# Cross layers of a recommender on 8 cores: the products of the first two chunks fed by TensorE, layer 1's weights loaded between stores and pairs

**Profiler page.** One profiled execution on the slowest core, in us unless ns is written; L12 is line 12 of the kernel. 1 busy time (PEld: TensorE's weight loads), 2 busy tenths in 40 slices (PEclk: granted clock), 3 DMA queues, 4 the chain that ended last, 5 costly groups with the idle time before them and its releaser, 6 DMA issues.

```text
span 403.4 us, 5888 instructions; the slowest of 8 cores (399.1 to 403.4 us)
## 1 busy us (share of the span) xinstructions
PE 356.5 (88%) x2356; PEld 352.5 (87%) x2356; DVE 343.0 (85%) x234; ACT 218.1 (54%) x510; POOL 25.3 (6%) x29
## 2 busy tenths in 40 slices
PE   0055899689999999999998999999999999999982
PEld 0045899589999999999998999999999999999981
DVE  1233998899999999999999999999999999999720
ACT  1011558283656374738484736676675757566610
POOL 3775000000000000000000000000000000000000
PEclk9996699769999999999999999999999999999995
DMA  4458789987947457888848283989466473910000
GB/s 141 91 137 233 207 249 245 221 216 207 219 117 200 148 133 181 225 207 214 211 122 213 69 208 92 231 211 214 135 143 163 110 190 81 230 42 0 2 0 0
DMA packets 24067, 63.12 MB, mean 156 GB/s; under 512 B 7399, under 2 KB 12939, under 8 KB 23937
## 3 DMA queue, kind: packets, MB, share of 16 engines
q1 hardware_dynamic: 20725, 59.70, 58.5%
q10 hardware_dynamic: 2548, 2.74, 2.4%
q0 software_dynamic: 768, 0.32, 0.9%
HBM read 60.58 MB, written 2.17 MB: 156 GB/s over the span
## 4 chain that ended last, share of the span: by engine, by line
PE 67%; DVE 11%; DMA 10%; SPq 5%; issue 4%; POOL 1%; ACT 0%; DVEq 0%; ACTq 0%
PE mix L662 64%; DVE z L582 5%; DMA x_rows<-gathered 4%; DVE z_lo L596 4%; DMA hidden<-hidden_rows 4%; PE mix L677 2%; SPq L322 2%; DVE w_split L549 1%; SPq L288 1%; SPq L314 1%; DMA all_ids<-ids 1%; PE mix L708 1%; DMA gathered<-table,table_rows 1%; POOL gathered L421 1%; DVE copied L602 0%
## 5 line engine op out<-in xcount | busy, mean ns | idle before, releaser
L662 PE MATMUL mix<-w_split,z_hi 126*128 126x400 f32 (+2 forms) x1104 | 226.0, 355 | 24.7 <-issue 23.3
L662 PEld LDWEIGHTS mix<-w_split,z_hi 126*128 126x128 f32 (+2 forms) x1104 | 201.6, 194 | 25.2 <-issue 23.2
L443 ACT ACTIVATE z_hi<-z 126x1792 fp32r<-126x1792 f32 (+5 forms) x91 | 136.7, 1503 | 108.5 <-DVE z L582 101.1
L596 DVE TENSOR_TENSOR z_lo<-z,z_hi 126x1792 fp32r<-126x1792 f32 (+5 forms) x91 | 161.0, 1770 | 0.2 <-issue 0.2
L582 DVE TENSOR_TENSOR z<-fields,hidden 126x1792 f32<-126x1792 f32 (+3 forms) x81 | 144.6, 1785 | 10.0 <-PE mix L662 7.0
L662 PEld LDWEIGHTS mix<-w_split,z_lo 126*128 126x128 f32 (+2 forms) x1104 | 140.6, 197 | 12.0 <-DVE z_lo L596 8.0
L662 PE MATMUL mix<-w_split,z_lo 126*128 126x200 f32 (+2 forms) x1104 | 141.6, 279 | 9.2 <-DVE z_lo L596 5.6
L488 ACT ACTIVATE mix<-mix,bias 100x32 f32<-100x32 f32 x176 | 44.7, 255 | 0.0
L450 ACT ACTIVATE copied<-mix 128x400 f32<-128x400 f32 x24 | 12.1, 505 | 47.9 <-PE mix L662 32.2
L488 ACT ACTIVATION_READ_ACCUMULATOR mix<-mix,bias 100x1 f32 x176 | 35.9, 204 | 0.0
L582 DVE TENSOR_TENSOR z<-pairs,x_own 117x1792 f32<-117x1792 f32 (+2 forms) x10 | 16.5, 1647 | 14.2 <-DMA pairs<-x_rows 14.2
(11 more groups left out here) (21 smaller groups left out, 16.6 us busy)
## 6 DMA issues: line engine op xcount, KB each, us to landing
fields<-x_rows SPq DMA_DIRECT2D x16, 882.0 KB
fields<-x_rows SPq DMA_DIRECT2D x16, 756.0 KB
fields<-x_rows SPq DMA_DIRECT2D x16, 640.0 KB, 13.2
pairs<-x_rows SPq DMA_DIRECT2D x6, 819.0 KB
hidden<-hidden_rows SPq DMA_DIRECT2D x16, 252.0 KB
w_raw<-w SPq DMA_DIRECT2D x4, 689.1 KB
w_raw<-w SPq DMA_DIRECT2D x4, 590.6 KB
hidden<-hidden_rows SPq DMA_DIRECT2D x16, 128.0 KB, 11.0
```

The costliest lines, as they stand in the source:

```text
L443: act.activation(z_hi[k % Z_SLOTS][area(k)], z[k % Z_SLOTS][area(k)], ACT.Copy).then_inc(hi_made, 1)
L596: dve.tensor_tensor(z_lo[k % Z_SLOTS][area(k)], z[k % Z_SLOTS][area(k)], z_hi[k % Z_SLOTS][area(k)].bitcast(F32), ALU.subtract).then_inc(l ...
L662: mm = pe.matmul(place[:, b, 0:len(halves) * MIX], part[k % Z_SLOTS][rows, i, P * b:P * (b + 1)], w[layer][rows, halves[0]:halves[-1] + 1, ...
```

**Old kernel.**

- time, median of 3 runs: 410.01 us (406.7 to 430.26)
- profiled execution: its time, span of the slowest core: 405.25 us, 403.4 us
- TensorE busy: 356.5 us (88%)
- VectorE busy: 343.0 us (85%)
- ScalarE busy: 218.1 us (54%)
- moved by DMA: 63.12 MB, mean 156 GB/s

**Computes.**

```python
# e: the rows of 39 tables for 512 samples, (512, 39, 32), f32
def layers(x, W, b):                    # sizes 200, 200, 200
    hidden, finals = x, []
    for i in range(3):
        z = jnp.einsum('bmd,bnd->bmnd', x, hidden).reshape(B, -1, D)
        cur = relu(jnp.einsum('bcd,co->bod', z, W[i]) + b[i][None, :, None])
        if i < 2:
            hidden, direct = cur[:, :100], cur[:, 100:]
        else:
            direct = cur
        finals.append(direct)
    return jnp.sum(jnp.concatenate(finals, axis=1), axis=-1)
h = jnp.concatenate([layers(e, W, b), dense_ctx], axis=1)       # (512, 416)
h = relu(h @ W_top1 + b_top1); h = relu(h @ W_top2 + b_top2); y = h @ W_top3
```

**Patch.** Chunks 0 and 1 of layer 0 no longer go through DRAM for their products. Their gathered rows are copied inside SBUF to 39 partitions (x_fed) and split in two fp32r parts, and TensorE multiplies them with 0/1 matrices made of the identity (to_rows), which puts each of the 117 rows' own and partner field in PSUM. ScalarE copies the own rows out, and VectorE multiplies them with the partner rows out of PSUM, at most two tiles at a time. The stores of chunks 0 and 1 come after all pairs, for the later layers. The five pieces of layer 1's weights are loaded between the stores and the pairs of chunks 2 to 7, and split behind units 2, 3, 4, 6 and 8 instead of the last two of layer 0 and the first three of layer 1. All loads of weights and mirrored weights bring 128 rows, padded with zeros, where they brought 117 or 126. There are 4 slots of pairs where there were 5, and W0's second piece is folded and split after the first products.

```diff
 GRID_SLOTS = 2
-PAIR_SLOTS = 5
+PAIR_SLOTS = 4
...
+FED = 2
+WRAPPED = FIELDS + TURNS * PARTNER_TILES - 1
+OWN_ROWS = -1
+def selections(k):
+    p, first, count = UNITS[k]
+    layer, c = PASSES[p]
+    if layer > 0 or c >= FED:
+        return []
+    own = [(OWN_ROWS, 1)] if first == 0 else []
+    return own + [(first + i, min(2, count - i)) for i in range(0, count, 2)]
+SELECTIONS = [(k, start, count) for k in range(END_UNIT[FED - 1]) for start, count in selections(k)]
+PRODUCTS_OF = [max(1, sum(start != OWN_ROWS for start, _ in selections(k))) for k in range(len(UNITS))]
+PRODUCTS = [sum(PRODUCTS_OF[:k + 1]) for k in range(len(UNITS))]
+assert all(PASSES[p] == (0, p) for p in range(FED)) and FED >= 2
+SELECTED_BEHIND = {(0, 0): (5, 6), (0, 1): (7,), (1, 0): (8,), (1, 1): (9,)}
+FIRST_SELECTIONS = 5
+assert FED == 2 and END_UNIT[0] == 2 and len(SELECTIONS) == 2 * FIRST_SELECTIONS
...
-SPLIT_BEHIND = {FIRST_UNIT[PASS_OF[1, 0]] - 2 + n: FIRST_PIECE[1] + n for n in range(LAYER_PIECES)}
+SPLIT_BEHIND = {k: FIRST_PIECE[1] + n for n, k in enumerate((2, 3, 4, 6, 8))}
...
             mirror = sb(place, "mirror", [P, PARTNER_TILES, MIX])
+            x_fed = [sb(place, f"x_fed{c}", [P, CHUNK]) for c in range(FED)]
+            own_fed = [sb(place, f"own_fed{c}", [P, CHUNK]) for c in range(FED)]
+            x_split = sb(place, "x_split", [P, FED, 2, CHUNK], F32R)
+            wrapped = sb(place, "wrapped", [P, WRAPPED])
+            to_rows = sb(place, "to_rows", [P, 1 + PARTNER_TILES, PAIR_ROWS], F32R)
...
             layer, first, count = PIECES[n]
-            source = (w0, w1, w2)[layer][rows_of(layer, first), first:first + count]
-            engine.dma_start(piece_raw(n), source).then_inc(raw_loaded[n], 16)
+            engine.dma_start(raw[layer][:, LO, first:first + count], (w0, w1, w2)[layer][:, first:first + count]
+                             ).then_inc(raw_loaded[n], 16)
         def load_mirror(engine, n):
             _, first, count = PIECES[n]
-            engine.dma_start(mirror[0:PAIR_ROWS, first:first + count], w0_mirror[:, first:first + count]
+            engine.dma_start(mirror[:, first:first + count], w0_mirror[:, first:first + count]
                              ).then_inc(mirror_loaded[n], 16)
+        def selection(n):
+            _, _, count = SELECTIONS[n]
+            return top_mix[0:PAIR_ROWS, n % 2, 0:count * CHUNK]
...
         def _(sp):
+            def feed_x(c):
+                for q in range(GATHERS):
+                    if c == 0:
+                        sp.wait_ge(gathered_first[q], 16)
+                    elif q == 0:
+                        sp.wait_ge(gathered_chunk[c], 16 * GATHERS)
+                    sp.dma_start(x_fed[c][GATHER_FIELDS * q:GATHER_FIELDS * (q + 1)].rearrange("f (b d) -> f b d", d=DIM),
+                                 gathered[0:GATHER, c, q]).then_inc(fed_loaded[c], 16)
...
                 def store(first, count, row):
                     rows = x_rows[c, row:row + count * GATHER_FIELDS, :].rearrange("f (b d) -> (f b) d", d=DIM)
                     sp.dma_start(rows.rearrange("(q r) d -> r q d", r=GATHER),
                                  gathered[0:GATHER, c, first:first + count]).then_inc(x_stored[c], 16)
-                if c > 0:
+                if c == 0:
+                    for q in range(GATHERS):
+                        sp.wait_ge(gathered_first[q], 16)
+                else:
                     sp.wait_ge(gathered_chunk[c], 16 * GATHERS)
-                    store(0, GATHERS, 0)
+                store(0, GATHERS, 0)
+                if c >= FED:
                     store(0, REPEATED_GATHERS, FIELDS)
-                    return
-                for q in range(GATHERS):
-                    sp.wait_ge(gathered_first[q], 16)
-                    if q < REPEATED_GATHERS:
-                        first = x_rows[c, q * GATHER_FIELDS, :]
-                        rows = bass.AP(tensor=first.tensor, offset=first.offset,
-                                       ap=[[DIM, GATHER], [FIELDS * CHUNK, 2], [1, DIM]])
-                        sp.dma_start(rows, gathered[0:GATHER, c, q:q + 1].to_broadcast([GATHER, 2, DIM])
-                                     ).then_inc(x_stored[c], 16)
-                    else:
-                        store(q, 1, q * GATHER_FIELDS)
+                else:
+                    store(0, 1, FIELDS)
             def load_pairs(c):
-                slot, p = c % PAIR_SLOTS, PASS_OF[0, c]
-                if c >= PAIR_SLOTS:
-                    sp.wait_ge(products_made, END_UNIT[PASS_OF[0, c - PAIR_SLOTS]])
-                sp.wait_ge(x_stored[c], 16 * (2 if c else GATHERS))
+                slot, first = (c - FED) % PAIR_SLOTS, x_rows[c, 0, :]
+                if c >= FED + PAIR_SLOTS:
+                    sp.wait_ge(products_made, products_until(PASS_OF[0, c - PAIR_SLOTS]))
+                sp.wait_ge(x_stored[c], 16 * 2)
                 sp.dma_start(x_own[slot][0:PAIR_ROWS],
                              x_rows[c, 0:FIELDS, :].unsqueeze(1).to_broadcast([FIELDS, TURNS, CHUNK])
-                             ).then_inc(pairs_loaded[slot][0], 16)
-                for part, (start, count) in enumerate(units_of(p)):
-                    first = x_rows[c, start:start + count, :]
-                    partners = bass.AP(tensor=first.tensor, offset=first.offset,
-                                       ap=[[CHUNK, FIELDS], [PARTNER_TILES * CHUNK, TURNS], [1, count * CHUNK]])
-                    sp.dma_start(pairs[slot][0:PAIR_ROWS, start:start + count].rearrange("p i s -> p (i s)"), partners
-                                 ).then_inc(pairs_loaded[slot][part], 16)
+                             ).then_inc(pairs_loaded[slot], 16)
+                partners = bass.AP(tensor=first.tensor, offset=first.offset,
+                                   ap=[[CHUNK, FIELDS], [PARTNER_TILES * CHUNK, TURNS], [1, PARTNER_TILES * CHUNK]])
+                sp.dma_start(pairs[slot][0:PAIR_ROWS].rearrange("p i s -> p (i s)"), partners
+                             ).then_inc(pairs_loaded[slot], 16)
             def load_hidden(g, grid, part):
                 p, slot = GRID_PASSES[g], g % GRID_SLOTS
...
+                if c < FED and part == 0:
+                    sp.wait_ge(x_stored[c], 16 * 2)
...
             sp.dma_start(all_ids[0:GATHER], ids).then_inc(ids_loaded, 16)
+            for start, count in [(0, FIELDS), (FIELDS, WRAPPED - FIELDS)]:
+                sp.dma_start(wrapped[0:FIELDS, start:start + count], identity[0:FIELDS, 0:count]).then_inc(wrapped_loaded, 16)
+            feed_x(0)
             load_mirror(sp, W0_PIECES - 1)
+            feed_x(1)
+            store_x(2)
+            load_raw(sp, FIRST_PIECE[1])
+            store_x(3)
+            load_pairs(2)
+            load_raw(sp, FIRST_PIECE[1] + 1)
+            store_x(4)
+            load_pairs(3)
+            store_x(5)
+            load_pairs(4)
+            load_raw(sp, FIRST_PIECE[1] + 2)
+            store_x(6)
+            load_pairs(5)
+            load_raw(sp, FIRST_PIECE[1] + 3)
+            store_x(7)
+            load_pairs(6)
+            load_raw(sp, FIRST_PIECE[1] + 4)
+            load_pairs(7)
             store_x(0)
-            load_pairs(0)
             store_x(1)
-            for c in range(1, CHUNKS - 1):
-                if c == 1:
-                    store_x(2)
-                load_pairs(c)
-                if c + 2 < CHUNKS:
-                    store_x(c + 2)
-            load_raw(sp, FIRST_PIECE[1])
-            load_pairs(CHUNKS - 1)
-            load_raw(sp, FIRST_PIECE[1] + 1)
             load_fields(0, 0, 0, UNIT, 0)
             wait_stored(0)
             load_hidden(0, 0, 0)
             load_fields(0, 0, UNIT, FIELD_TILES[0] - UNIT, 1)
-            load_raw(sp, FIRST_PIECE[1] + 2)
-            load_raw(sp, FIRST_PIECE[1] + 3)
             load_hidden(0, 1, 2)
             load_fields(0, 1, 0, FIELD_TILES[1], 2)
-            load_raw(sp, FIRST_PIECE[1] + 4)
             sp.dma_start(mixed[HIDDEN:TOP1_ROWS], context_t).then_inc(context_loaded, 16)
...
                 act.dma_start(tile, source).then_inc(small_loaded, 16)
-            for n in range(W0_PIECES):
-                split_hi(n)
+            split_hi(0)
+            split_x_hi(0)
+            copy_own(0)
             for k in range(len(UNITS)):
                 make_hi(k)
+                if k < W0_PIECES - 1:
+                    split_hi(k + 1)
+                    split_x_hi(1)
+                if k == END_UNIT[0] - 1:
+                    copy_own(1)
                 if k in SPLIT_BEHIND:
...
                 rows, tiles = area(k)
+                if selections(k):
+                    dve.wait_ge(own_copied, c + 1)
+                    for n, (unit, start, count) in enumerate(SELECTIONS):
+                        if unit == k and start != OWN_ROWS:
+                            dve.wait_ge(rows_selected, n + 1)
```

(98 more changed lines are left out.)

**After the run.** The kernel now needs 1.2% more time.

The changed kernel takes 411.82 us (median of 6 runs, 410.36 to 412.91); the kernel before, run again beside it, 406.41 us. The ratio is 1.0124, with a 95% interval of 1.0095 to 1.0152: slower by 1.2%.

A forecast was written before the change was run, and what follows sets the result against it. TensorE was taken to bound the kernel from 100 us on, unchanged, and transfers to set the pace before. Layer 1 beginning near 73 us, 9 us earlier, gave 410 - 9 = 401 us, range 394 to 409.

The forecast's parts named there:

- The 9 us: Start of layer 1: TensorE begins it 9 us earlier and the steady part moves with it, 410 - 9 = 401 us.
- TensorE was to begin near 18 us: Kernel start: copy inside SBUF, split, selection and small products replace a store and a load, TensorE beginning some 5 us earlier.
- The selecting matmuls and small products: Chunks 0 and 1 of layer 0: 32 selecting matmuls and eight small products cost about 4 us, mostly in idle time.
- The transfers were said to set the pace up to 100 us: Before 100 us: transfers are busy 0.73 to 0.96 of the windows, so what the change can win is there.
- 1.9 MB less in the queue is 8 us: Load queue: two chunks of pairs no longer loaded, 1.9 MB, which at 234 GB/s is 8 us.
- The first product of layer 1 near 69 us: Start of layer 1: 3.2 MB of weights ahead of the last pairs leave part of the gain; 69 us, not 72.39.
- the forecast had it near 73: TensorE's start of layer 1: near 73 us, 9 us earlier, its first matmuls having begun at 82.06.
- The splits taken out of the stretch behind that product: Behind layer 1's first product: weights already there and split, taking 7.2 us of VectorE out of that stretch.
- The rival that the forecast priced at 410 us: Layer 0: chunk 2's pairs behind the first weight piece, layer 1's weights starve layer 0, layer 1 starts at 82; 410 us.
- its falling clock: Within the 410 us rival: TensorE idles at 30 to 45 us and its clock falls.

**Why the prediction was wrong.**

The forecast was 401 us, faster by 9 us; measured were 411.82 us against 406.41, slower by 5.4 us. The 9 us were taken off 410.01 us, the median of three runs of the kernel before, which lies 3.6 us above the median of six.

The main cause of the loss is that the first product of layer 1, the point from which VectorE runs nearly without a gap, comes later: at 77.7 us in the mean of the cores instead of 70.5, and on the slowest core at 85.46 us instead of 72.39. It comes later because the change puts 7.3 us more work of VectorE ahead of it (38.96 us before, 46.22 us after, in the mean of the cores) and takes none of VectorE's idle time there away (31.6 us before, 31.5 after; on the slowest core it grows from 33.55 to 39.19 us). The two parts of the change add up to that work: tried alone, the weights' new places bring 5.1 us of it and the feeding 2.1 us. Behind that product the kernel is faster by 5.73 us, from the first to the sixth product of layer 1, and from there to the end both take the same (304.9 and 304.5 us). 13.07 - 5.73 - 0.4 makes the 6.9 us by which the slowest cores differ. In these two executions the mean core is only 2.6 us longer (400.8 and 403.4 us); the rest of the 6.9 us is that the cores now lie further apart.

Step by step:

- TensorE was to begin near 18 us, some 5 us earlier. Seven cores began at 17.95 to 20.12 us and the slowest one at 21.86, against 20.95 to 23.25 before, 2.9 us earlier in the mean. It bought nothing, since chunk 2 and all that follows need their own gathers, stores and loads. The selecting matmuls and small products, put at 4 us in all, took 8.8 us of TensorE and 5.0 us of VectorE.
- The transfers were said to set the pace up to 100 us, busy 0.73 to 0.96 of the windows. That leaves out the first window of the kernel before, where their share was 0.47 at 114 GB/s (the last two columns):

```profile
0.00:20.00 20.00, 0.00 (x0) 0.00 (x0) 3.52 (x4) 2.85 (x3) 11.64 (x16) 1.00 0.47 114
```

- That 1.9 MB less in the queue is 8 us is the step that failed first. With the feeding alone 63 GB/s were moved from 10 to 30 us on the slowest core, where the kernel before moved 113 on its slowest core, and 203 against 230 from 30 to 60 us. The bytes had been moved while the transfers had room. On the die that the late signals spared, the queue waited 14.1 to 15.2 us for gathers in front of its stores, much as before the change (10.7 to 15.3 us), and chunk 7's pairs were issued at 47.9 to 53.1 us instead of 49.3 to 53.5. The feeding alone made the kernel 409.45 us, 1.1% slower.
- The first product of layer 1 near 69 us, since the 3.2 MB of weights in front take back only part of that gain, failed in the other direction by 4 to 16.5 us, and TensorE began layer 1 at 84.1 us in the mean and 91.48 on the slowest core (79.7 and 82.06 before), where the forecast had it near 73. The five pieces among the pairs moved the issue of chunk 7's pairs to 54.3 to 61.7 us. ScalarE also waits for the third piece ahead of the copy that VectorE needs (8.26 us on core 5, and 7.02 us of waiting on VectorE). With the weights' new places alone the kernel took 407.35 us, 0.7% slower. With the pieces loaded early but split late it took 411.7 us: without ScalarE's wait nothing was won, so that wait does not decide.
- The splits taken out of the stretch behind that product: forecast 7.2 us, measured 5.73. The mechanism held, but one of the five splits, 1.61 us, already stood ahead of the product in the kernel before; the other four took 5.59 us. And all five now stand ahead of it, where the forecast charged them nothing. VectorE had had 3.7 us of idle time from 60 to 80 us and has none now.
- Not foreseen at all: in chunks 0 and 1, whose rows TensorE now selects, each product waits for TensorE and in part for ScalarE, and on one die these signals come late. On the slowest core of the changed kernel the copy of the own rows starts at 43.82 us although its matmuls began at 28.03, and VectorE is idle for 16.31 us. With one chunk fed and the weights in their old places the waits for chunk 1's rows were gone, and the kernel still took 409.86 us; layer 1's hidden rows, behind the late stores, then came as late as 76.46 us. With two chunks fed and the stores earlier it was 409.53 us, with one fed and the store earlier 408.93 us.

The rival that the forecast priced at 410 us, pairs and layer 0 starved by the weight pieces, is closer to what happened in that layer 0 ends late. Its price was no gain, though, and the loss is 5.4 us; its falling clock did not come (TensorE's granted clock was 0.982 against 0.952 in the mean over the span, on the slowest cores); and feeding without the weights' new places lost as much, 1.1%. It is VectorE that has no slack left.

The Trainium skill, "DMA: Bandwidth & Descriptors", section "Queues, rings and completion order", says that on each DMA engine descriptors are consumed in ring order. The trace fits that: with the feeding alone the small stores of chunks 0 and 1, issued from 53.83 us on behind two loads of pairs and two weight pieces, let the load that waits for chunk 0's go only at 66.95 us.

What stays open: why the late signals come, and why, with one chunk fed and its store early, the pairs of chunks 6 and 7 still come up to 6.4 us late on some cores and not on others (the first product at 67.8 to 76.7 us). In the kernel with the weights' new places alone one core of each pair of neighbours (0 and 1, 2 and 3, and so on) has its first product of layer 1 4.0 to 4.9 us after the other, and there 223 to 247 GB/s are moved from 30 to 60 us where the other has 265 to 278; what they might share isn't shown. The 128-row loads of weights and the four slots of pairs, parts of all fed kernels here, were not tried alone.

**What to carry to other kernels.**

Bytes taken out of a queue are time only where the queue is full: look at the rate in the very stretch where they were moved, and at what the next transfer waits for. Work moved forward costs nothing only where it falls into a wait that would have stood anyway: count the work ahead of the point where the critical engine starts to run through, and not only what leaves the stretch behind. On eight cores the slowest one shows every disturbance (the first product lay within 4.3 us over the cores before and within 12.4 us after). And a wait for a transfer that stands in the order of an engine which also serves the critical one holds both (8.26 us of ScalarE, 7.02 us of VectorE), though taking it out helps only if nothing else is waited for there: here it won nothing.

**What the runs showed of the hardware.**

In each profiled execution of a kernel that feeds two chunks, VectorE or ScalarE on cores of one die waits for signals of TensorE's work until 36 to 44 us from the start, by up to 17 us, with no releaser in the profile; it was die 0 in the changed kernel and die 1 in the one with the feeding alone. The kernel before has it too, on die 0; VectorE is idle for 6.92 us behind it. Its slowest core, in the timeline:

```profile
32.10 1.60 PE L662 MATMUL mix<-w_split,z_lo 117*128 117x200 f32 x6 [3.52 <-issue]
...
40.44 0.50 ACT L450 ACTIVATE copied<-mix 128x400 f32<-128x400 f32 x1 [8.17 <-remote]
```

The copy waits for matmuls that began at 32.10 us and took 1.60. What delays the signals isn't shown by any run here, nor whether the recording of the trace has a part in it.
